# Attention's ramp, its last group and a norm of a fused decoder layer put in another order

**Profile.** One profiled execution on the slowest core, in us unless ns is written; L12 is line 12 of the kernel. 1 busy time (PEld: TensorE's weight loads), 2 busy tenths in 40 slices (PEclk: granted clock), 3 DMA queues, 4 the chain that ended last, 5 costly groups with the idle time before them and its releaser, 6 DMA issues.

```text
span 240.7 us, 4833 instructions; the slowest of 8 cores (238.2 to 240.7 us)
## 1 busy us (share of the span) xinstructions
PE 230.4 (96%) x1728; PEld 196.1 (81%) x1728; DVE 176.9 (74%) x446; ACT 166.1 (69%) x336; POOL 76.3 (32%) x138
## 2 busy tenths in 40 slices
PE   6799899999999999899999899999999999999995
PEld 6577688586686668667988479999999999999994
DVE  2668699576696537767987988988787888878642
ACT  3446599576694444587564228979999999999761
POOL 6384499968689520046235000000000000000000
PEclk9889999999999999999999999999999999999999
DMA  5569994427700069940000005362536271000001
GB/s 108 188 117 197 247 304 166 157 47 230 198 2 3 0 231 313 316 191 0 4 0 0 0 0 188 165 256 97 207 144 253 98 295 57 0 1 3 0 3 44
DMA packets 9559, 29.07 MB, mean 121 GB/s; under 512 B 3976, under 2 KB 5648, under 8 KB 8512
## 3 DMA queue, kind: packets, MB, share of 16 engines
q1 hardware_dynamic: 9264, 28.43, 36.8%
q10 hardware_dynamic: 272, 0.33, 0.7%
HBM read 28.43 MB, written 0.33 MB: 120 GB/s over the span
## 4 chain that ended last, share of the span: by engine, by line
PE 84%; DVE 6%; issue 3%; DMA 2%; ACT 2%; POOL 1%; ACTq 1%; DVEq 0%; POOLq 0%
PE ps L1475 19%; PE ps L1490 18%; PE ps L527 12%; PE ps L502 6%; PE ps L541 5%; PE ps L446 3%; DMA biased<-in_onehot 2%; PE ps L1455 2%; PE ps L569 2%; PE ps L1412 2%; PE ps L560 1%; PE ps L458 1%; PE ps L489 1%; PE ps L1331 1%; PE ps L1265 1%
## 5 line engine op out<-in xcount | busy, mean ns | idle before, releaser
L1475 PE MATMUL ps<-x_half,w_half 128*128 128x256 f32 x384 | 56.4, 282 | 0.5 <-ACT x_half L1227 0.5
L669 DVE CUSTOM_DVE_ANT_0 biased<-ps,strip 128x512 f32<-128x512 f32 x64 | 41.7, 688 | 16.6 <-PE ps L502 15.1
L1475 PEld LDWEIGHTS ps<-x_half,w_half 128*128 128x128 f32 x384 | 50.2, 189 | 0.7 <-ACT x_half L1227 0.7
L1490 PE MATMUL ps<-w_half,h_hi 128*128 128x256 f32 x256 | 48.3, 282 | 0.0
L300 POOL TENSOR_SCALAR biased<-biased,row_max 128x512 f32<-128x512 f32 x64 | 43.4, 694 | 15.5 <-DVE row_max L669 15.2
L351 ACT ACTIVATE probs<-ps 128x1024 f32<-128x1024 f32 x32 | 32.3, 1022 | 18.4 <-PE ps L527 18.0
L1597 DVE TENSOR_TENSOR w_half<-w_raw,w_half 128x512 fp32r<-128x512 f32 x64 | 44.0, 689 | 0.9
L1748 DVE TENSOR_TENSOR h_lo<-ctxT,h_hi 128x256 fp32r<-128x256 f32 x64 | 27.2, 425 | 18.6 <-ACT h_hi L1240 17.6
L1490 PEld LDWEIGHTS ps<-w_half,h_hi 128*128 128x128 f32 x256 | 39.5, 190 | 0.6 <-issue 0.3
L527 PEld LDWEIGHTS ps<-flip,biased 128*128 128x128 f32 x256 | 29.5, 141 | 9.4 <-POOL biased L300 5.3
L1237 ACT ACTIVATE ctxT<-ps,bias 128x256 f32<-128x256 f32 x64 | 30.4, 476 | 9.0 <-PE ps L1475 5.6
(11 more groups left out here) (237 smaller groups left out, 310.0 us busy)
## 6 DMA issues: line engine op xcount, KB each, us to landing
w_raw<-in_w_exp SPq DMA_DIRECT2D x8, 2048.0 KB, 9.8
strip<-scratch_bias SPq DMA_DIRECT2D x16, 448.0 KB, 5.7
w_ffn<-in_w_ffn SPq DMA_DIRECT2D x1, 768.0 KB, 5.8
w_qkv<-in_w_qkv_t SPq DMA_DIRECT2D x1, 512.0 KB, 6.8
ctxT<-in_ctx_cols SPq DMA_DIRECT2D x1, 512.0 KB, 5.3
lin_v<-in_ctx_in SPq DMA_DIRECT2D x4, 128.0 KB, 3.6
x_in<-in_x SPq DMA_DIRECT2D x3, 128.0 KB, 3.3
w_key<-in_w_key SPq DMA_DIRECT2D x1, 257.0 KB
```

Of the source, the lines that this page charges most:

```text
L669: dve.tensor_tensor_reduce(out=biased[:, step % RING, :], in0=ps[:, SCORE_BANKS[step % len(SCORE_BANKS)], :], in1=strip[:, h % STRIPS, at: ...
L1475: mm = pe.matmul(ps[:, n % ZR, 0:OWN], w_half[:, e % 2, wh, 0, c * HID + k * P:c * HID + (k + 1) * P], x_half[:, xh, c, :], start=(i == 0 ...
L1490: mm = pe.matmul(ps[:, 4 + 2 * (e % 2) + i, 0:CH], rhs[:, n % HR, i * P:(i + 1) * P], w_half[:, e % 2, wh, 1, k * CH:(k + 1) * CH], start= ...
```

**Timings so far.**

| | before |
|---|---|
| time, median of 3 | 243.8 us |
| profiled execution, its time | 242.46 us |
| its span on the slowest core (core 2) | 240.7 us |
| spans of cores 0 to 7 | 239.8, 240.1, 240.7, 238.2, 239.9, 239.1, 238.5, 240.6 us |
| mean granted clock of cores 0 to 7 | 0.990, 1.000, 0.993, 1.000, 0.993, 0.993, 1.000, 0.993 |
| PE, DVE, ACT, POOL busy | 96%, 74%, 69%, 32% |
| PE busy, 150 us to the end | 87.82 of 90.7 us |

**Computes.**

```python
x = x + attention(layernorm(x))      # 16 heads of 16, w_qkv, relative-position bias, softmax, w_proj
x = x + mlstm(layernorm(x), ctx, ctx)   # 4 heads of 64: gates with a running sum and maximum, decay-weighted
                                     # scores, each head scaled by its rms
x = x + ffn(layernorm(x))            # all of this on the normed rows:
# q, k, v = x@Wq+bq, x@Wk+bk, x@Wv+bv; x = x + softmax(q k^T / 16) v @ Wo + bo
# gates = softmax(x@Wg + bg); y = sum over 8 experts of gates * (relu(x@W1 + b1)@W2 + b2); x + y
```

**Modification.**

- Ramp: the stacks of the second half of the heads use banks 3, 5, 4, 7, and all values go through bank 6 (the second pair waits for the copy of the first). Scores 2 and 3 are issued before the last values, and DVE copies one of its two last stack blocks ahead of units 2 and 3 and one behind them. The context products for tiles 2 and 3 move from step 2 to step 5. ACT prepares `q_apart` later.
- Three more warm-up matmuls stand between the first x transposes and the bias lines.
- The gate weights and then the context are loaded ahead of w_proj and b_row.
- In the last group the first projection comes behind the values of both halves.
- The norm of x3 takes statistics of the first 128 columns, then of the last 128, and joins them; the last head's output and its statistics go by pairs of tiles. The second pair's transposes stand behind the value products of tile 0, and `q_in` takes its first half first.
- One split of an expert's weights (`split_low`) moves behind the two row maxima.

```diff
...
@@ -202,14 +202,14 @@
...
-        CONTEXT_STEP = 6
...
-        VALUE_BANKS = (5, 6)
-        STACK_BANKS = ((0, 1, 2, 7), (0, 1, 2, 7), (2, 7, 3, 4), (2, 7, 3, 4))
+        VALUE_BANK = 6
+        STACK_BANKS = ((0, 1, 2, 7), (0, 1, 2, 7), (3, 5, 4, 7), (3, 5, 4, 7))
...
@@ -229,9 +229,9 @@
...
             sp.wait_ge(wv_loaded, 16)
+            s.load_first(sp)
             for to, of in ((w_proj[:], w_proj_t.rearrange("(c p) n -> p c n", p=P)), (b_row[:], b_proj)):
                 sp.dma_start(to, of).then_inc(setup_loads, 16)
-            s.load_first(sp)
 
...
@@ -354,7 +354,11 @@
...
-                    if t % 2 == 0 and h + 4 < HEADS:
+                    if two == 0:
+                        set_apart(1, 1)
+                    elif two == 1:
+                        set_apart(2, 0)
+                    elif t % 2 == 0 and h + 4 < HEADS:
                         set_apart(h // 2 + 2, t // 2)
...
@@ -398,7 +402,6 @@
             copy_stacks(3)
             copy_values(1)
             set_apart(1, 0)
-            set_apart(1, 1)
             for step in range(END):
                 at_step(step)
             for half in range(2):
...
             def v_products(t):
-                if t % 2 == 0:
-
-                    pe.wait_ge(lo_done, VALUE_BANKS[t // 2] - QK_BANKS[0] + 1)
+                if t == 0:
+
+                    pe.wait_ge(lo_done, VALUE_BANK - QK_BANKS[0] + 1)
+                if t == 2:
+
+                    pe.wait_ge(v_done, 1)
...
                 for i, (wh, xh) in enumerate(((0, 0), (1, 0), (0, 1))):
                     for c in range(CT):
-                        mm = pe.matmul(ps[:, VALUE_BANKS[t // 2], (t % 2) * CH:(t % 2 + 1) * CH],
+                        mm = pe.matmul(ps[:, VALUE_BANK, (t % 2) * CH:(t % 2 + 1) * CH],
...
             def at_step(step):
-                if 2 <= step < UNITS and step % 2 == 0:
-                    if step == 2:
-
-                        pe.wait_ge(stack_act, 8)
-                        pe.wait_ge(stack_dve, 8)
-                    if step + 1 >= len(SCORE_BANKS):
-                        pe.wait_ge(s.maxed, step + 2 - len(SCORE_BANKS))
+                if 4 <= step < UNITS and step % 2 == 0:
+                    pe.wait_ge(s.maxed, step + 2 - len(SCORE_BANKS))
                     scores(step)
                     scores(step + 1)
-                    if step == 2:
-                        context_gates((2, 3), s.CONTEXT_BANK)
                 u = step - T_LAG
                 if 0 <= u < UNITS:
                     pe.wait_ge(shifted, u + 1)
+                    if u == 0:
+
+                        pe.wait_ge(stack_act, 8)
                     if u == 2:
 
+                        pe.wait_ge(stack_dve, 7)
                         pe.wait_ge(v_done, 2)
                     if u % 2 == 0 and (u >= 4):
...
                     mm.then_inc(turned, 1)
+                if step == 5:
+
+                    pe.wait_ge(stack_dve, 8)
+                    context_gates((2, 3), s.CONTEXT_BANK)
...
@@ -585,9 +592,6 @@
                         mm = pe.transpose(ps[:, ATT_T_BANKS[half], t * P:(t + 1) * P], att[:, 2 * half + t, P:CH], ident[:])
                     mm.then_inc(attT_ps, 1)
 
-                pe.wait_ge(setup_loads, 16 * 2)
-                pe.wait_ge(attT_done, 1)
-                project(0, 0)
                 pe.wait_ge(exped, UNITS // 2 - 2)
                 pe.wait_ge(att_done, LAST)
                 half_values(0, range(TT))
@@ -595,6 +599,9 @@
                 half_values(1, range(TT // 2))
                 turn_out(0)
                 half_values(1, range(TT // 2, TT))
+                pe.wait_ge(setup_loads, 16 * 2)
+                pe.wait_ge(attT_done, 1)
+                project(0, 0)
                 turn_att(0)
                 project(0, 1)
...
@@ -613,6 +620,7 @@
             pe.wait_ge(setup_pool, 4)
             keep_warm(WARM_UP)
             turn_x(range(2))
+            keep_warm(3)
             bias_lines()
             turn_x(range(2, TT))
             keep_warm(3)
@@ -631,11 +639,14 @@
             pe.wait_ge(stack_dve, 4)
             scores(0)
             scores(1)
+            scores(2)
             pe.wait_ge(s.zc_done, 1)
             stack_rows(2)
             v_products(0)
             v_products(1)
             stack_rows(3)
+            pe.wait_ge(s.maxed, 1)
+            scores(3)
             v_products(2)
             v_products(3)
             for step in range(2, END):
...
@@ -751,8 +762,11 @@
             copy_stacks(2)
             at_step(0)
             at_step(1)
-            copy_stacks(3)
-            for step in range(2, END):
+            copy_stacks(3, (1,))
+            at_step(2)
+            at_step(3)
+            copy_stacks(3, (3,))
+            for step in range(4, END):
                 at_step(step)
             last_group()
...
@@ -861,9 +875,9 @@
 
     def load_first(self, sp):
         _, ctx_cols, gate_w, _ = self.inputs
-        sp.dma_start(self.ctxT[:], ctx_cols.rearrange("(c p) n -> p c n", p=P)).then_inc(self.ctx_loaded, 16)
         sp.dma_start(self.gate_raw[:], gate_w).then_inc(self.gate_loads, 16)
         sp.dma_start(self.gate_row[:], self.gate_bias).then_inc(self.gate_loads, 16)
+        sp.dma_start(self.ctxT[:], ctx_cols.rearrange("(c p) n -> p c n", p=P)).then_inc(self.ctx_loaded, 16)
...
@@ -1198,12 +1213,12 @@
             copy_fold(1)
             act.activation(b_qk[:], ps[:, FOLD_QK_BANKS[0], CH + 2:CH + 2 + (CT + 1) * REPEAT_ONE]
                            .rearrange("p (n r) -> p n r", r=REPEAT_ONE)[:, :, 0], ACT.Copy).then_inc(fold_qk_done, 1)
-            for half in range(2):
-                copy_columns(1, half)
+            copy_columns(1, 0)
             act.wait_ge(small_loads, 16 * SMALL)
-            act.wait_ge(xT_act, 4)
-            act.wait_ge(xT_dve, 4)
-            act.activation(q_in[:], xnT[:, :, OWN:SEQ], ACT.Copy, scale=half_is[:, 1:2]).then_inc(picked_1, 1)
+            act.wait_ge(xT_act, 3)
+            act.wait_ge(xT_dve, 3)
+            act.activation(q_in[:], xnT[:, :, 0:OWN], ACT.Copy, scale=half_is[:, 0:1]).then_inc(picked_1, 1)
+            copy_columns(1, 1)
             act.wait_ge(fold_qk_done, 2 * CT + 1)
             for c in range(CT):
                 act.wait_ge(q_ps, c + 1)
@@ -1404,7 +1419,8 @@
             mm.then_inc(fold_qk_ps, 1)
             keep_warm(KEEP_WARM)
 
-            turn_rows(1)
+            turn_half(1, 0)
+
             def value_products(tiles):
 
                 for t in tiles:
@@ -1416,7 +1432,9 @@
             columns_done(1, 0)
             pe.wait_ge(fold_done, 1)
             pe.wait_ge(fold_qk_done, 2 * CT + 1)
-            value_products((0, 1))
+            value_products((0,))
+            turn_half(1, 1)
+            value_products((1,))
             columns_done(1, 1)
             value_products((2,))
             pe.wait_ge(q_in_done, 1)
@@ -1524,21 +1542,31 @@
                 dve.wait_ge(ln_stats, TT * phase + t + 1)
                 dve.bn_aggr(mv[:, t, :], stats[:, t, :]).then_inc(ln_mv, 1)
 
...
+            def first_columns():
+
+                dve.wait_ge(x3_pool, POOL_STEPS)
+                dve.wait_ge(x3_steps, TT + 1)
+                for t in range(TT):
+                    dve.bn_stats(stats_of_half[:, t, 0, :], x3[:, t, 0:P]).then_inc(half_stats, 1)
+
+            def second_columns(tiles):
+                dve.wait_ge(x3_pool, POOL_STEPS * len(POOL_HEADS))
+                for t in tiles:
+                    dve.wait_ge(x3_steps, TT + 1 + t + 2)
+                    dve.bn_stats(stats_of_half[:, t, 1, :], x3[:, t, P:CH]).then_inc(half_stats, 1)
+                for t in tiles:
+                    dve.wait_ge(half_stats, TT + t + 1)
+                    dve.bn_aggr(mv[:, t, :], stats_of_half[:, t].rearrange("p a n -> p (a n)")).then_inc(ln_mv, 1)
 
...
-            def head_output(h):
+            def head_output(h, tiles=range(TT)):
 
                 n = (TT + 1) * DVE_HEADS.index(h)
...
+                if tiles[0] == 0:
+                    dve.wait_ge(f_acts, 2 * h + 2)
+                    dve.tensor_tensor(factor[:, 0, h], factor[:, 6, h], factor[:, 2, h], ALU.mult).then_inc(x3_steps, 1)
+                    dve.wait_ge(x3_steps, n + 1)
+                    dve.wait_ge(g_done, h + 1)
...
+                for t in tiles:
                     dve.scalar_tensor_tensor(out=x3[:, t, mine], in0=lin_g[:, h, t], scalar=factor[:, 0, h, t:t + 1],
...
@@ -1646,14 +1675,18 @@
             head_output(1)
             head_sums(2)
             head_sums(3)
-            head_output(3)
-            row_statistics(1, x3)
+            first_columns()
+            for pair in (range(2), range(2, TT)):
+                head_output(3, pair)
+                second_columns(pair)
             normalise(1, x3)
 
             for half in range(2):
                 copy_columns(1, half)
             dve.wait_ge(picked_1, 1)
```

(44 more changed lines are left out.)

**After the run.** Faster: a run takes 0.69% less time than it did.

The changed kernel took 242.44 us, against 244.03 us before, medians of 20 runs each. The ratio is 0.9931 with a 95% interval of 0.9905 to 0.9958. Runs in which a whole die or a pair of cores ran at a far lower clock are left out of the counts and ratios, and the ratios also leave out the few runs over 1.5% above the fastest of the same kernel (here two of the changed kernel, at 245.2 and 245.4 us). The profiled execution took 242.39 us, and its slowest core spanned 240.6 us, against 240.7 us before. So the one pair of profiles hardly shows the gain.

A forecast was written before the change was run, and what follows sets the result against it. TensorE was taken to bound the kernel from 29 us on, so a reordering is worth the idle time it fills. 0.4 + 0.4 - 0.4 + 0.2 = 0.6, with the clock 0.9 us, gave 242.9 us, range 241.1 to 244.1.

The forecast's parts named there:

- the other 0.3: Whole kernel: beyond the steps' 0.6 us, something for the clock was added, making 0.9 us faster.
- TensorE bounds the kernel from 29 us on, so a core's start decides its end: Whole kernel: TensorE is nearly always busy from 29 us on, so cores whose attention starts early end early.
- The ramp gains 0.4 us on a core bound by its strip, 0.3 on others: Start of attention: scores 2 and 3 made early gain 0.4 us behind a late strip, at most 0.3 on core 3.
- The rival: Later transposes and value products in a single bank cost more than the ramp gives: 244.4 us; no separate chance given.
- The extra warm-up matmuls are worth nothing on a core that waits for its strip: Kernel start: the half clock at 11 us may go, but the strip still holds core 2's first units; counted as nothing.
- The projection moved behind the last values gains 0.4 us: Last group: the 0.43 us projection falls mostly into TensorE's 0.41 us wait for attended rows, gaining 0.4 us.
- Norm in halves: Norm of x3: more and shorter statistics on DVE, but they fill its 0.60 us wait for ACT; about even.
- The second pair's transposes inside the value products lose 0.4 us: After the norm: these transposes no longer run inside TensorE's 1.48 us wait for normed rows; 0.4 us lost.
- The later split gives 0.2 us: Split of an expert's weights: first row maximum gets back about 0.4 us, the output row's wait keeps some; 0.2 gained.

**Why the prediction was right, and where its steps missed.**

**The main cause.** Most of the measured gain is that long runs went, runs in which some core spans 242 us or more. The kernel before had 17 of them in 58 runs (median 244.98 us, the other 41 had 242.72). The four kernels with the new ramp (other banks, scores 2 and 3 made early, split stack copies) had 4 in 65; the new ramp alone had 0 of 12 and took 242.18 us, the whole change had 2 of 30 and took 242.38 and 242.62 us without them.

What makes a run long was traced in kernels with the old ramp. The slowest core is mostly one whose second bias strip (the bias for one head, which a DMA loads and VectorE waits for) lands late. There TensorE idled for 1.5 to 3.2 us on six cores, and on five of them its clock then fell from 2.4 to 1.2 GHz at 28 to 30 us. This lasted 3.4 or 6.8 us and made the stretch from the second attention unit to the last group's values 1.5 or 3.0 us longer (63.1 and 64.6 us instead of 61.6); these cores ended at 241.2 to 244.7 us. With three extra warm-up matmuls alone the kernel took 244.87 us against 242.91 (ratio 1.007), and 10 of 12 runs were long. With six more matmuls that fill the idle time at that place it took 243.13 us (ratio 0.999), and 1 of 9 was long. The work behind the strip is also shorter in the new ramp, by 0.67 us: 5.72 us instead of 6.39 from the second attention unit to the first scores of the second head pair.

Two things stay open. No trace was taken of a long run of the kernel before. For it the late fall of the clock rests on the kernels with the same ramp and on its runs: of its 24 cores at 242 us or more, 22 had a mean clock of 0.984 to 0.986, and none of the 168 cores at 0.997 or above reached 242 us. But 96 cores at 0.986 or below ended under 242 us, so a low mean clock alone doesn't make a core late. And why the clock holds in the new ramp isn't shown: TensorE idled there too, for 1.59 us in the profile of the changed kernel, and kept 2.4 GHz. In the old ramp a core that had idled 1.70 us kept it as well.

The Trainium skill, in "TensorE: Matmul & The Clock Gate", section "HAM oscillation — how this bites in real kernels", says that waits of TensorE for DMA can send its clock back to half, so that the next work starts slowly. The traces agree in part. After 3.13 us of waiting the first matmuls came at half clock. After 1.65 us the clock held for 2 us more, and only then came transposes in 1.97 us instead of 1.09.

**The total.** It was predicted at 242.9 us, 0.9 us faster, and came at 242.44 us, 1.6 us faster than the runs beside it. The direction, the range and "within 1%" held. Its working fits less well. The steps add up to 0.6 us; the other 0.3 were put down to the clock, which a step before had been counted as nothing. On a core bound by its strip the reordered stages gave 0.84 us in the traces. Most of the 1.6 us is how often runs are long, which the prediction didn't have: 14 of the 20 runs of the kernel before in that comparison took over 243.6 us, against 17 of 58 later. Measured again, the whole change took 242.63 us against 243.57, a ratio of 0.9971 (0.9937 to 1.0004). So the size of the gain is 0.3 to 0.7%, and that it came near the forecast is partly luck. Leaving out the long runs, it is only 0.1 to 0.3 us (242.72 to 242.62 and 242.38), less than the stages gave; in the one pair of profiles a strip that landed 1.07 us later took it back, and whether the change makes the strips later was not tested.

**TensorE bounds the kernel from 29 us on, so a core's start decides its end: right in the main.** After the change core 3 began its second unit 3.89 us before core 2 and ended 3.4 us before it, and eight cores spent 115.5 us each from the first transposes to the experts. A late fall of the clock is the exception: it costs 1.5 or 3.0 us behind the start.

**The ramp gains 0.4 us on a core bound by its strip, 0.3 on others: right in kind, too small on a core bound by its strip.** It measured 0.67 us (6.39 to 5.72) there and 0.24 us (6.37 to 6.13) on others, and with the new ramp alone the rest of attention gave 0.15 of it back. TensorE began again 1.96 us behind the strip instead of 2.00; the gain is that less work stands between there and those scores. The rival, that the values in a single bank would cost more than the ramp gives, wasn't seen: in the new ramp TensorE waited for row maxima, and not for the copy of the first values.

**The extra warm-up matmuls are worth nothing on a core that waits for its strip: this step failed.** The slowest core of before had 3.4 us of half clock in the first 14 us and still waited 1.03 us for its strip, as the prediction had it. Where the half clock lasted 6.8 us this didn't hold: with the new ramp alone, two such cores had no wait for the strip and ended at 240.7 and 240.9 us, among the slowest. And the sum held no second fall of the clock: a core that reaches the strip earlier idles longer there. With the old ramp the matmuls cost 0.7%. In the new ramp they take away most of the first stretch: with the ramp alone 4.3 cores per run had a mean clock under 0.995, with the matmuls in addition 0.6. Their share of the time there is not settled, since the ratios 0.9976 and 0.9962 lie within each other's intervals.

**The projection moved behind the last values gains 0.4 us: this step failed.** The 0.41 us taken for TensorE's idle time was idle time of the weight loads; the matmuls before them were still streaming. The projection left one place (0.43 us) and took 0.63 us in the other. Against the kernel with the new ramp and the warm-up matmuls only, the whole change takes 0.43 us less up to the values (58.65 to 58.22 us from the first transposes) and 0.48 us more behind them (8.36 to 8.84 us): nothing was won.

**Norm in halves, about even: off by 0.29 us.** That stage went from 6.21 to 5.92 us, since the first columns' statistics (0.86 us for four) run while ScalarE makes the last factor.

**The second pair's transposes inside the value products lose 0.4 us: right in kind.** They cost 0.24 us (4.10 to 4.34 us); the combining of the query's two halves on DVE became shorter at the same time, 0.75 us instead of 1.06.

**The later split gives 0.2 us: right.** The stage took 0.28 us less (11.37 to 11.09).

**What to carry to other kernels.**

Find the event that releases the slowest core, here a strip's DMA, and count only what lies behind it; then ask what an engine that arrives there earlier will do while it waits. Where TensorE waits longer its clock may fall to half, as it did here on five of the six cores that had waited over 1.5 us in the old ramp, so a saving ahead of a wait can make a kernel slower. The spans and clocks of many runs show this where one profile doesn't. Idle time of the weight loads is not idle time of TensorE: look for it in the matmul rows or in the chain.

**What the runs showed of the hardware that was not expected.**

- The clock's fall can come in the middle of busy work (about 2 us after TensorE had begun again, with the warm-up matmuls alone) or with the first matmul behind the idle time (at 28 us, with the new order of the loads alone), and not after each idle time. Idle times of 1.51 and 1.65 us were followed by it, and ones of 1.70 us (warm-up matmuls alone, core 1) and 1.59 us (whole change, core 2) were not. The lengths of these idle times alone don't tell which.
- Of cores 0 and 1, 2 and 3, 4 and 5, 6 and 7 one of each pair is late. In 30 runs of the whole change the two spans of such a pair differed by 1 us or more in 119 of 120 pairs. In the profile after, the late second units are on cores 1, 2, 5 and 6, one of each pair (25.50, 26.10, 24.33 and 24.95 us, the others 22.05 to 22.69). The Trainium skill, in "HBM Reference", section "Specifications (TRN2)", says that the two cores of a pair share their memory's bandwidth; that this makes one core's strips wait for the other's would fit, and wasn't tried.
